# Selective scan and gated attention on 8 cores: prologue end and direction change reordered, short zero products in TensorE's pauses, Wp applied behind the probabilities

### What is the reference?

```python
h = tokens(x, txt)                                  # 114 tokens x 192 channels for each sequence
xz = einsum('bld,ed->bel', layernorm(h), in_proj_w)
# for both directions (the second on the reversed sequence):
xc = silu(causal_depthwise_conv(xin, conv_w, conv_b))
x_dbl = einsum('bdl,cd->bcl', xc, x_proj_w)         # step input (12 rows), B (16), C (16)
dt = softplus(einsum('brl,dr->bdl', dt_r, dt_w) + dt_b)
h_t = h_t * exp(dt_t * A) + dt_t * B_t * u_t        # 384 channels x 16 states
y = einsum('bdn,bn->bd', h_t, C_t) + u * D
h = h + out_proj(y * silu(z), both directions)
# second part, with x = layernorm(h), 3 heads e of 64 channels:
w_e = softmax of the two largest of softmax(relu(x @ Wg1 + bg1) @ Wg2 + bg2)
ve = x @ Wv[e] + bv[e]
att = softmax(causal_mask(qe @ ke.T * scale))
h = h + concat_e(w_e * (att @ ve)) @ Wp + bp
```

### What does the change do?

- The work at the end of the prologue and in the first blocks has another order: the second direction's convolution of one channel third is cut into four products set between the turns, the diagonals of the first direction are made one by one between GpSimd's multiplications, and ScalarE takes two of the three copies of turned step products.
- The second direction's steps are prepared later in the loop, and `dt`, `dtu`, their turns and their copies are done in thirds.
- TensorE gets products on zeros: 512 columns wide (2 and 1 in blocks 1 and 2, 5 ahead of the probabilities' turn), and 128 columns wide in blocks 9 to 12 (12, 8, 9 and 4), accumulated into unused columns.
- Wv times Wp is no longer made. The values are x times Wv (192 columns for all heads); probabilities times values go to PSUM, are copied to SBUF (`att`), and then multiplied by Wp. The late weights are loaded right behind the others, before the first store of the C rows. The gate's chain on VectorE has another order, and one of the last two multiplications with C moves from VectorE to GpSimd.

```diff
-ON_DVE = UNITS - 2
+ON_DVE = UNITS - 1
...
-PE_AT = {"x_proj": 3, "b_turn": 4, "dt_proj": 4, "dt_last": 5, "skip": (7, 15), "dtu": 10, "wvp": (14,)}
-ACT_AT = {"silu": 2, "rows": 3, "bT": 4, "dx": (4, 13), "abs": 5, "exp": 6, "log": 7, "woutc": 8, "turned": 12,
-          "wvo": (17,)}
-DVE_AT = {"s1": (12, 13), "s2": 15, "dt": 17, "dtu": 19}
-POOL_AT = (5, 6, 7, 8)
+PE_AT = {'x_proj': 5, 'dt_proj': 6, 'dt_last': 7, 'dtu': (10, 11, 12), 'skip': (15, 20)}
+ACT_AT = {'silu': 5, 'rows': 6, 'first': 7, 'exp': 8, 'log': 9, 'turned': (11, 13, 14), 'dx': (11, 15), 'woutc': 15}
+DVE_AT = {'s1': (15, 16), 's2': 17, 'dt': (18, 19, 23)}
+POOL_AT = (6, 7, 9, 15)
+SPREAD0 = (0, 2, 4)
+FILL = {1: 2, 2: 1}
+LAST_FILL = 5
+LOOP_FILL = {9: 12, 10: 8, 11: 9, 12: 4}
...
-        wvp = sb("wvp", [HD, E, 2 * (CP + 1) + C])
+        wv = sb("wv", [CP + 1, CK, E * HD])
+        wp = sb("wp", [128, 2, C])
...
-        wvo = sb("wvo", [CP + 1, E, CK, C])
-        vo = sb("vo", [T, B, E, C])
+        val = sb("val", [T, B, E * HD])
+        att = sb("att", [128, B, 2, T])
...
+            for dst, src in ((wv, wv_in), (wp, wp_in), (wqk, wqk_in), (qc, qc_in), (mask, mask_in), (back, back_in)):
+                sp.dma_start(dst[:], src).then_inc(s["ld_tail"], 16)
+            sp.dma_start(wg2[HD:CM, :], wg2_in).then_inc(s["ld_tail"], 16)
...
-            gp.wait_ge(s["hs"], 1)
-            for q in range(1, GROUPS):
-                spread(0, q)
...
+                if k // 2 in SPREAD0 and k % 2 == 0:
+                    gp.wait_ge(s["dtuv"], DK)
+                    spread(0, 1 + SPREAD0.index(k // 2))
...
             softplus0(1)
             decay(0)
             softplus0(2)
+            decay(1, range(0, 2))
             ac.wait_ge(s["turn"], 2)
             ac.activation(dtuT[:, 0, 1, :], bank(TURN, 128, B * 128), ACT.Copy).then_inc(s["dT1"], 1)
-            decay(1)
+            decay(1, range(2, STATES))
+            ac.wait_ge(s["turn"], 3)
+            ac.activation(dtuT[:, 0, 2, :], bank(TURN, 128, B * 128, 256), ACT.Copy).then_inc(s["dT2"], 1)
...
+                if m in ACT_AT["turned"]:
+
+                    i = ACT_AT["turned"].index(m)
+                    ac.wait_ge(s["turn"], DK + i + 1)
+                    ac.activation(dtuT[:, 1, i, :], turned_bank(i), ACT.Copy).then_inc(s["dTd"], 1)
...
-            numerators(0)
             ac.wait_ge(s["gm2"], 1)
             ac.activation(gate[:, 4, :, :], gate[:, 3, :, :], ACT.Exp).then_inc(s["gex"], 1)
+            numerators(0)
             numerators(1)
             ac.wait_ge(s["vp"], 1)
-            ac.activation(flat(vo[:, 0, 0:2, :]), bank(VALUES[0][0], T, 2 * C), ACT.Copy).then_inc(s["vo0"], 1)
-            ac.activation(vo[:, 0, 2, :], bank(VALUES[0][1], T, C), ACT.Copy).then_inc(s["vo0"], 1)
+            ac.activation(val[:, 0, :], bank(VALUES[0], T, E * HD), ACT.Copy).then_inc(s["val0"], 1)
             for b in range(B):
                 ac.wait_ge(s["ptp"], b + 1)
                 ac.activation(flat(probT[:, b, :, :]), bank(PROB_T[b], T, E * T), ACT.Copy).then_inc(s["pte"], 1)
+            for b in range(B):
+                ac.wait_ge(s["head"], 2 * b + 1)
+                ac.activation(att[0:HD, b, 1, :], bank(PROB_T[b], HD, T, E * T), ACT.Copy).then_inc(s["att2"], 1)
...
-            correction0(0)
+            rectified(0)
+            corrected(0)
             step0(0)
-            turned0(0)
-            correction0(1)
+            rectified(1)
+            ve.wait_ge(s["turn"], 1)
+            ve.tensor_copy(dtuT[:, 0, 0, :], bank(3, 128, B * 128)).then_inc(s["dT0"], 1)
+            corrected(1)
             step0(1)
-            correction0(2)
+            rectified(2)
             scan(0)
+            corrected(2)
             step0(2)
             scan(1)
-            turned0(2)
...
-                if k == DVE_AT["dt"]:
+                if k in DVE_AT["dt"]:
+
+                    i = DVE_AT["dt"].index(k)
                     ve.wait_ge(s["xlog"], DK + 1)
                     ve.wait_ge(s["s2"], DK + 1)
-                    ve.tensor_tensor(flat(dt[:, 1, :, :]), flat(spl[:]), flat(spr[:]), ALU.subtract)\
-                      .then_inc(s["dtv"], 1)
-                if k == DVE_AT["dtu"]:
-                    ve.wait_ge(s["dtv"], DK + 1)
+                    ve.tensor_tensor(dt[:, 1, i, :], spl[:, i, :], spr[:, i, :], ALU.subtract).then_inc(s["dtv"], 1)
+                    ve.wait_ge(s["dtv"], DK + i + 1)
                     ve.wait_ge(s["xcs"], 2 * DK)
-                    ve.wait_ge(s["turn"], DK)
-                    ve.tensor_tensor(dtu[:].rearrange("p i x c -> p (i x) c")[:, :, 0:HALF],
-                                     flat(dt[:, 1, :, :]).rearrange("p (h c) -> p h c", c=HALF),
-                                     flat(xc[:, 1, :, :]).rearrange("p (h c) -> p h c", c=HALF), ALU.mult)\
+                    ve.wait_ge(s["dT2"], 1)
+                    ve.tensor_tensor(dtu[:, i, :, 0:HALF], lanes(dt[:, 1, i, :]), lanes(xc[:, 1, i, :]), ALU.mult)\
...
+            for b in range(B):
+                ve.wait_ge(s["pe_"], E * (b + 1))
+                link(ve.reciprocal(rscl[:, b, :], rsum[:, b, :]))
+                link(ve.tensor_tensor(rscl[:, b, :], rscl[:, b, :], wexp[:, b, :], ALU.mult))
+                weighted(b)
             ve.wait_ge(s["vp"], 2)
-            ve.tensor_copy(flat(vo[:, 1, 0:2, :]), bank(VALUES[1][0], T, 2 * C)).then_inc(s["vo1"], 1)
-            ve.tensor_copy(vo[:, 1, 2, :], bank(VALUES[1][1], T, C)).then_inc(s["vo1"], 1)
+            ve.tensor_copy(val[:, 1, :], bank(VALUES[1], T, E * HD)).then_inc(s["val1"], 1)
+            for b in range(B):
+                ve.wait_ge(s["head"], 2 * b + 2)
+                ve.tensor_copy(att[:, b, 0, :], bank(HEADS[b], 128, T)).then_inc(s["att01"], 1)
...
+            def stay_warm(n):
+
+                for _ in range(n):
+                    mm(bank(Y[1], 128, 128, DI), warm[:, 0:128], warm[:, 0:128], False, True, skip_group_check=True)
...
-                elif m == PERDIR:
-                    pe.wait_ge(s["dTd"], 2)
-                    pe.wait_ge(s["D1"], GROUPS)
+                else:
+                    if q == 0:
+                        pe.wait_ge(s["dTd"], i + 1)
+                    if i == 0:
+                        pe.wait_ge(s["D1"], q + 1)
...
             conv(1, 0, PREP, 0, 4).then_inc(s["cv1"], 1)
-            conv(1, 1, PREP, NT, 8).then_inc(s["cv1"], 1)
             pe.wait_ge(s["dtuv"], 1)
             turn_u(0, 3, 0).then_inc(s["turn"], 1)
+            conv(1, 1, PREP, NT, 8, (0,))
             inputs_first(0)
             inputs_second(0)
             pe.wait_ge(s["bT0"], 1)
             pe.wait_ge(s["dtuv"], 2)
             turn_u(1, TURN, 0).then_inc(s["turn"], 1)
+            conv(1, 1, PREP, NT, 8, (1,))
             pe.wait_ge(s["s1"], DK)
-            pe.wait_ge(s["xexp"], DK)
+            pe.wait_ge(s["xabs"], DK)
 
             for m in range(BLOCKS):
                 if m:
                     inputs_second(m)
+                    if m == 1:
+                        keep_warm(FILL[1], Y[1])
+                        pe.wait_ge(s["dtuv"], DK)
+                        turn_u(2, TURN, 256).then_inc(s["turn"], 1)
+                        conv(1, 1, PREP, NT, 8, (2,))
+                    if m == 2:
+                        conv(1, 1, PREP, NT, 8, (3,)).then_inc(s["cv1"], 1)
+                        keep_warm(FILL[2], Y[1])
+                    stay_warm(LOOP_FILL.get(m, 0))
                     pe.wait_ge(s["hs"], 2 * m)
                 if m + 1 < BLOCKS:
                     inputs_first(m + 1)
-                if m == 0:
-                    pe.wait_ge(s["dtuv"], DK)
-                    turn_u(2, TURN, 0).then_inc(s["turn"], 1)
-                if m == PE_AT["x_proj"]:
-                    pe.wait_ge(s["dT2"], 1)
-                    x_proj(1, TURN)
-                if m == PE_AT["b_turn"]:
...
-                if m == PE_AT["dtu"]:
-                    pe.wait_ge(s["s1"], DK + 2)
-                    pe.wait_ge(s["dtuv"], DK + 1)
-                    for i in range(2):
-                        last = turn_u(i, PREP, 256 * i)
+                if m in PE_AT["dtu"]:
+
+                    i = PE_AT["dtu"].index(m)
+                    if i == 0:
+                        pe.wait_ge(s["s1"], DK + 2)
+                    if i == 2:
+                        pe.wait_ge(s["dTd"], 1)
+                    pe.wait_ge(s["dtuv"], DK + i + 1)
+                    for b in range(B):
+                        last = pe.transpose(turned_bank(i)[:, 128 * b:128 * (b + 1)],
+                                            dtu[:, i, 2 * b:2 * b + 2, :].rearrange("p h c -> p (h c)"), ident)
                     last.then_inc(s["turn"], 1)
-                    turn_u(2, TURN, 0).then_inc(s["turn"], 1)
-                if m in PE_AT["wvp"]:
-
-                    pe.wait_ge(s["ld_tail"], 96)
-                    pe.wait_ge(s["dTd"], 1)
-                    value_weights(0, PREP)
...
```

(122 more changed lines are left out.)

23 lines of the change are left out of this document (removed).

### Where does the old version spend its time?

How to read it: one execution, slowest core, us unless ns; L and a number is a source line. 1 busy time by engine, 2 the same in 40 slices (tenths; PEclk the granted TensorE clock), 3 DMA queues, 4 the chain that set the end, 5 groups by cost and what they waited for, 6 DMA issues and landing times.

```text
span 121.7 us, 1923 instructions; the slowest of 8 cores (118.6 to 121.7 us)
## 1 busy us (share of the span) xinstructions
PE 107.6 (88%) x680; PEld 77.4 (64%) x680; DVE 80.4 (66%) x141; ACT 70.6 (58%) x178; POOL 66.1 (54%) x60
## 2 busy tenths in 40 slices
PE   5978999885499999989839999999999898999992
PEld 2375984772237566657428576767557678768991
DVE  0003257768986616999994889688988953266941
ACT  4001378885996069999968995998000012582830
POOL 8200933410789363699999498679889910030000
PEclk9999999999855599999995999999999999999999
DMA  3989000189860002880000000000000000000001
GB/s 102 172 228 230 24 0 0 21 175 183 226 269 3 0 5 45 197 345 32 0 0 0 5 3 0 0 0 0 5 0 0 0 0 0 5 3 3 0 12 46
DMA packets 3480, 7.11 MB, mean 58 GB/s; under 512 B 1567, under 2 KB 2273, under 8 KB 3214
## 3 DMA queue, kind: packets, MB, share of 16 engines
q1 hardware_dynamic: 3470, 6.99, 23.1%
HBM read 6.78 MB, written 0.20 MB: 57 GB/s over the span
## 4 chain that ended last, share of the span: by engine, by line
PE 76%; DVE 9%; DMA 5%; issue 3%; POOL 1%; ACT 1%; SPq 1%; DVEq 0%; ACTq 0%; POOLq 0%
PE ps L819 73%; DMA early<-in_wtok 5%; DVE hs L649 3%; PE ps L879 2%; POOL hc L336 1%; DVE dtu L682 1%; DVE dtu L631 1%; DVE dt L627 1%; PE ps L1121 1%; DVE spr L616 1%; DVE zT L697 0%; PE ps L1047 0%; ACT g L519 0%; DVE spr L620 0%; ACT rstd L364 0%
## 5 line engine op out<-in xcount | busy, mean ns | idle before, releaser
L649 DVE TENSOR_TENSOR_SCAN hs<-dA,ps 128x456 f32<-128x456 f32 x48 | 49.8, 1087 | 11.9 <-ACT dA L381 7.8
L336 POOL TENSOR_TENSOR hc<-hs,cbc 128x912 f32<-128x912 f32 (+1 forms) x25 | 45.4, 1827 | 12.1 <-DVE hs L649 10.7
L381 ACT ACTIVATE dA<-dt,negA 128x226 f32<-128x226 f32 x96 | 37.3, 472 | 0.9 <-DVE dt L627 0.5
L819 PE MATMUL ps<-D,early 57*128 57x228 f32 x192 | 31.1, 425 | 4.6 <-DVE hs L649 3.3
L819 PE MATMUL ps<-c,hc 128*114 128x128 f32 x192 | 28.0, 291 | 0.5 <-DVE hs L649 0.3
L819 PEld LDWEIGHTS ps<-c,hc 128*114 128x114 f32 x192 | 21.8, 141 | 7.6 <-issue 6.0
L819 PEld LDWEIGHTS ps<-D,early 57*128 57x128 f32 x192 | 16.5, 202 | 14.9 <-DVE hs L649 7.2
L319 POOL TENSOR_TENSOR D<-eye,bT 128x456 f32<-128x456 f32 x8 | 9.8, 1231 | 8.2 <-DVE hs L649 6.5
L395 ACT ACTIVATE wvo<-ps 97x384 f32<-97x384 f32 x3 | 1.5, 489 | 14.6 <-PE ps L819 14.6
L294 POOL TENSOR_TENSOR D<-c 128x512 f32<-128x512 f32 x3 | 3.1, 1039 | 8.2 <-DMA c<-in_c 8.2
L413 ACT ACTIVATE sq<-cenA 96x228 f32<-96x228 f32 x2 | 0.8, 392 | 9.7 <-DVE cenA L572 9.7
(11 more groups left out here) (161 smaller groups left out, 141.9 us busy)
## 6 DMA issues: line engine op xcount, KB each, us to landing
cbc<-c_rows SPq DMA_DIRECT2D x2, 1368.0 KB, 10.6
cbc<-c_rows SPq DMA_DIRECT2D x2, 456.0 KB, 6.3
early<-in_wtok SPq DMA_DIRECT2D x2, 288.0 KB, 4.7
win<-in_win SPq DMA_DIRECT2D x2, 288.0 KB, 8.0
wqk<-in_wqk SPq DMA_DIRECT2D x1, 312.0 KB
wvp<-in_wvp SPq DMA_DIRECT2D x1, 289.5 KB
wout<-in_wout SPq DMA_DIRECT2D x1, 288.0 KB, 8.4
c<-in_c SPq DMA_DIRECT2D x1, 262.0 KB, 8.0
```

Of the source, the lines that this page charges most:

```text
L336: gp.tensor_tensor(o.rearrange("p (b n t) -> p b n t", b=n, t=T), x.rearrange("p (b n t) -> p b n t", b=n, t=T), c, ALU.mult).then_inc(s[" ...
L381: ac.activation(dst[:, n, :, lo:hi], bt(dt[:, d, i, :])[:, :, lo:hi], ACT.Exp, scale=negA[:, d, i, q * STATES + n:q * STATES + n + 1]).the ...
L649: ve.tensor_tensor_scan(o, a, b_, 0.0, op0=ALU.mult, op1=ALU.add).then_inc(s["hs"], 1)
L819: return pe.matmul(o, w, x, start=start, stop=stop, **kw)
```

### How fast was the old version?

| | |
|---|---|
| time, median of 3 runs | 124.09 us (123.55 to 125.54) |
| the profiled execution's own time | 123.45 us |
| its span on the slowest core (0) | 121.7 us; the other cores 118.6 to 120.0 us |
| mean granted TensorE clock, core 0 | 0.943 |
| busy, core 0 | TensorE 107.6, VectorE 80.4, ScalarE 70.6, GpSimd 66.1 us |
| share of the chain that ended last | TensorE 76%, VectorE 9%, DMA 5% |

### Faster or slower?

Change in run time: -3.4%.

The changed kernel took 120.33 us, median of 4 runs (118.98 to 121.80), against 123.82 us of the kernel before (123.10 to 125.54, 4 runs). The ratio is 0.9658, with a 95% interval of 0.9601 to 0.9714: faster by 3.4%, about 4.2 us. Every ratio here leaves out runs in which more cores of a die ran at a low clock, in this case those of 121.38 and 121.80 us.

What follows compares the result with a forecast made beforehand. TensorE sets the time, most where its clock is low; 3.3 + 0.7 + 1.3 + 0.8 + 0.9 + 0.7 - 0.9 = 6.8 us saved gives 117.3 us, range 113.0 to 121.5 us.

Steps and rivals of the forecast that it cites:

- First low stretch: 34 to 46 us, TensorE at mean clock 0.63; short products and spread convolution keeping the clock up give back 3.3 us.
- Second low stretch: 64 to 70 us, TensorE at mean clock 0.77; keeping the clock up gives back about 0.7 us.
- Direction change in thirds: At the direction change, step products handed over in thirds instead of 1.54 us at once save about 1.3 us.
- Earlier first scan: Start of the kernel: the first scan comes earlier, estimated to save 0.8 us.
- The end: End chain of 5.90 us: fewer value products save 0.9 us, dropped Wv times Wp products 0.7 us.
- the values: At the end, 8 of 24 value-product records stay, 2.9 us less; only 0.9 us counted because of VectorE's gate chain.
- the products of Wv and Wp: The six Wv times Wp products, partly in the last adds, give 0.7 us.
- The last adds: Where part of the six Wv times Wp products lay; those products together were to give 0.7 us.
- Zero products: 33 short products in the loop, 0.09 us each, 3 us in all, mostly in pauses; charged 0.9 us.

### Why the time came out as it did, and where the prediction was right or wrong

The kernel got faster by 3.4% (0.9601 to 0.9714) because TensorE's clock stays up in the first blocks of the loop. Before, every core ran at the lower level (1.2 GHz) for 10.2 us, beginning at 29 to 33 us, and the first eight scans took 14.4 us; in the changed kernel they took 10.2 us, and in its profile one core of eight still fell there, for 6.8 us. With the cut convolution put back whole and the three early zero products removed, and nothing else undone, the clock fell on all eight cores and the kernel took 123.58 us, 1.0045 (0.9995 to 1.0094) of the time before. So without that pair no gain is left. It is not all of the gain in the first blocks, though: there the median core took 11.3 us, 1.1 us more than in the changed kernel, and the other 3.1 us of the 4.2 us belong to the rest of the new order, of which no single part was tested. The time went back whole because two cores fell again at 59 and 107 us; what links the first fall to the later ones stays open. The forecast, 117.3 us, was too low by 3.0 us (by 1.7 us against the fastest run), mainly as one term had the wrong sign.

- **First low stretch, forecast to give back 3.3 us if filled pauses keep the clock up: right in the mechanism, and undersized.** The stretch between the first and the ninth scan got 4.2 us shorter; in one and the same program, a core with 10.3 us of low clock took 4.0 us longer there than its neighbours. Either filling does it on most cores: with the three zero products alone removed no core fell and the stretch took 9.7 us, so that beside the cut convolution they cost 0.5 us; with the convolution alone put back one core of eight fell, and the kernel took 122.10 us, as the slowest core sets the time.
- **Second low stretch, forecast 0.7 us.** Before, only the slowest core had it, and took 13.1 us from the 17th to the 25th scan against 11.5 us on the others. That is 1.6 us of the slowest core alone. Now two of eight cores still have one there, at no cost in that stretch (15.5 us, as the others), because TensorE is waiting.
- **Direction change in thirds, forecast to save 1.3 us: the step that failed.** The stretch got 4.0 us longer. The prediction took VectorE's product of 1.54 us as work that can be divided by three (two thirds of it are 1.0 us, so 1.3 us was more than that row gives). Half of it was a wait for GpSimd's multiplication of 1.97 us, and a third of the work may wait for a whole one: one piece took 0.40 us, two took 2.05 us, and the six pieces 6.5 us in place of 3.0 us. With `dt` and `dtu` computed whole again and all else as changed, the kernel took 117.95 us, the median span fell from 117.6 to 115.7 us, and the direction change took 14.1 us, 12.7 us on the one core that kept its clock there. Those 12.7 us are still 1.2 us more than the 11.5 us of before, and that part stays unexplained.
- **Earlier first scan, forecast 0.8 us: right in sign, undersized,** 1.2 us. VectorE had sat idle for 0.88 us waiting for TensorE's first turn, and now does step work there; one of its instructions of 0.40 us moved behind the first scan. The last `dtu` took 1.03 us while GpSimd made diagonals and takes 0.40 us now that GpSimd waits for it, but it comes behind the first scan, in the next stretch.
- **The end, forecast 0.9 us for the values and 0.7 us for the products of Wv and Wp.** The value products fell from 4.4 to 1.6 us, but VectorE's gate chain took their place on the path, as argued. The two terms were oversized: from the last scan to the end the six cores that kept their clock near 105 us take 24.5 to 25.2 us, where the eight of before took 25.4 to 26.1 us, about 1 us less in place of 1.6 us; a core that falls to the low clock near 105 us takes 27.1 us. The last adds gave nothing that shows: the 15 scan intervals ahead of them grew by 0.6 us.
- **Zero products, forecast to cost 0.9 us for the 33 in the loop: oversized.** Those cost nothing, since the direction change took 15.5 us with and without them; the three wide ones in blocks 1 and 2, put at nothing, cost 0.5 us beside the cut convolution. With all of them removed the end took 28.6 us, on core 4 at a clock of 0.54: there they pay. The prediction had no low clock at the end among its terms; before, that core's clock was 1.00 there without them, with TensorE busy 11.89 of 13 us in place of 10.06 us.

The Trainium skill, "TensorE: Matmul & The Clock Gate", section "What's actually happening", says that activity releases the throttle; the runs agree, for with the pauses filled the clock stayed near 1.00 in the first blocks, on seven of eight cores with zeros alone and on all eight with real products alone.

The median over the cores of the profiled executions fell by only 1.8 us (119.4 to 117.6 us), the time by about 4.2 us: before, one core had two low stretches and 121.7 us, while in the run of 119.28 us no core is above 117.5 us now.

### What carries over to other kernels?

When a low granted clock follows short pauses of TensorE (0.5 to 0.6 us each ahead of the fall on core 4 here), fill them, with real products where there are some, as these have to be done anyway, and judge it by all cores: one of eight that falls sets the time. When work is taken out of a stretch, as at the end here, look whether the clock holds without it. Before cutting a VectorE product of two SBUF tensors into pieces, look at what GpSimd does beside it; if part of its duration is a wait, every piece may pay that wait again. When a stretch gets faster, look at the next handoff: engines arrive there in a new phase, and what used to meet the end of a neighbour's instruction can meet its start.

### What was not expected of the hardware?

- VectorE's 128x228 product of two SBUF tensors took 0.40 us beside an idle GpSimd and 2.05 us when GpSimd's 1.98 us multiplication had started 0.19 us earlier. Started first, VectorE kept its speed (0.84 us for 128x684) and GpSimd's instruction took 2.46 us. Scans with one SBUF input beside PSUM kept about 1.09 us throughout.
- The low clock is not the same on all cores of one execution. With the convolution put back, core 0 had 0.63 from 28 to 42 us and core 4 had 1.00, in the same program; and low stretches between 55 and 112 us showed on one core of eight in one kernel and on all eight in another. Why one core falls and its neighbour does not stays open.
